# Split attention logits in three of four quarters, one read for projection and direction logits, and another order behind the loop

## What was changed

The keys and the queries of the second attention are split into a rounded half and the rest (GpSimd makes Kbhi and Kblo, ScalarE Q1hi, VectorE Q1lo), and the logits of the first three quarters come from three `f32r` products; the last quarter keeps its plain product. The direction logits' columns are put beside the projection's, so that one read with scale and offset fetches both. Behind the loop, `base_residual(2)` stands behind `margins(2)` and so behind both `last_normalise`, `last_product(2)` stands between the two `last_out1`, two banks are changed, and the `keep_clock` products ahead of `projections(3)` become fewer.

```diff
 # GpSimd
             pool.wait_ge(kb_ok, 1)
+            whole = Kb[:, :, :, :].rearrange("p b i k -> p b (i k)")
+            link(nc.gpsimd.tensor_copy(Kbhi[:, :, :], whole))
             inverse_root(2, 0)
+            nc.gpsimd.tensor_tensor(Kblo[:, :, :], whole, Kbhi[:, :, :].bitcast(fp32), ALU.subtract).then_inc(k1_ok, 1)
+            pool.wait_ge(k1_ok, 1)
 # ScalarE (Q1hi, Q1lo = Zhi, Zlo), called at k == 8 of each unit loop of a quarter m >= 1
+            def q1_high(q):
+                act.wait_ge(q1_rot, q + 1)
+                copy(Q1hi[:, columns_of(q)], Qr[:, 0, :]).then_inc(q1_hi, 1)
 # VectorE: called behind rotate(0) and choose(2, 1), and for p = 1, 2 behind gated(E * m + 1)
+            def q1_low(q):
+                dve.wait_ge(q1_hi, q + 1)
+                nc.vector.tensor_tensor(Q1lo[:, columns_of(q)], Qr[:, 0, :], Q1hi[:, columns_of(q)].bitcast(fp32), ALU.subtract).then_inc(q1_ok, 1)
 # lengths(q): projection and direction logits in one (lg is now a slice of pj)
-                    last = nc.vector.scalar_tensor_tensor(pj[:, t, :], projected(q)[:, k, 0:PROJ], rstd[:, t:t + 1], W1s[:, W1["bp"]], ALU.mult, ALU.add)
+                    last = nc.vector.scalar_tensor_tensor(pj[:, t, :], projected(q)[:, k, 0:PROJ + E1], rstd[:, t:t + 1], W1s[:, W1["bp"]], ALU.mult, ALU.add)
 # choose_one(q)
-                for k in range(TQ):
-                    t = q * TQ + k
-                    last = nc.vector.scalar_tensor_tensor(lg[:, t, :], projected(q)[:, k, PROJ + RSUM:PROJ + RSUM + E1], rstd[:, t:t + 1], offset[:, :], ALU.mult, ALU.add)
-                link(last)
                 link(nc.vector.reduce_max(mx[:, ts], lg[:, ts, :], AX.X))
 # VectorE behind the loop
             lengths(2)
-            base_residual(2)
             choose_one(2)
             last_normalise(0)
             last_normalise(1)
             margins(2)
+            base_residual(2)
             residual1(3)
 # nat1(q), for each of the two tiles
-                    nc.tensor.matmul(to, Qr[:, 0, t * P:(t + 1) * P], Kb[:, b, :, :].rearrange("p i k -> p (i k)"), start=True, stop=False)
+                    if q < NQ - 1:
+                        nc.tensor.matmul(to, Q1hi[:, at], Kbhi[:, b, :], start=True, stop=False)
+                        nc.tensor.matmul(to, Q1hi[:, at], Kblo[:, b, :], start=False, stop=False)
+                        nc.tensor.matmul(to, Q1lo[:, at], Kbhi[:, b, :], start=False, stop=False)
+                    else:
+                        nc.tensor.matmul(to, Qr[:, 0, t * P:(t + 1) * P], Kb[:, b, :, :].rearrange("p i k -> p (i k)"), start=True, stop=False)
 # TensorE behind the loop
             transposes(3, 2)
-            keep_clock(4)
+            keep_clock(3)
             nat1(3)
             projections(2)
-            keep_clock(4)
+            keep_clock(2)
             turn(3, 0)
             turn(3, 1)
-            keep_clock(2)
             last_values(0)
             last_values(1)
             gated_down_rows(2)
-            keep_clock(8)
+            keep_clock(2)
             last_out1(0)
+            last_product(2)
             last_out1(1)
-            last_product(2)
-            keep_clock(2)
             transposes(3, 3)
```

More of the change, by code:

```diff
@@ L51 @@
 W1, W1W = columns(("r", E), ("q", D), ("qrot", D), ("k", D), ("krot", D), ("v", HD1), ("o", D), ("rms", 1),
-                  ("pd", PROJ + RSUM + E1), ("base", D), ("up", D), ("bp", PROJ), ("sim", E1 * PROJ), ("temp", 1))
+                  ("pd", PROJ + E1 + RSUM), ("base", D), ("up", D), ("bp", PROJ + E1), ("sim", E1 * PROJ), ("temp", 1))
 def fused_layers(nc, x, ctx_nat, ctx_t, ctx_4, mask, c0, w0, c1, w1, up_w, down_w, out):
@@ L110, in fused_layers @@
         mnT = sb("mnT", [P, B, KC]); Kr = sb("Kr", [P, 2, B, KC]); Kb = sb("Kb", [P, B, H1, KC])
+        Kbhi = sb("Kbhi", [P, B, H1 * KC], f32r); Kblo = sb("Kblo", [P, B, H1 * KC], f32r)
         V1 = sb("V1", [KC, B, HD1])
@@ L114, in fused_layers @@
         mx1 = sb("mx1", [P, TILES, H1])
+        Q1hi, Q1lo = Zhi, Zlo
         Qr = sb("Qr", [P, 2, SQ]); Pn1 = sb("Pn1", [P, TQ, H1 * KC]); sq = sb("sq", [P, TQ, PROJ])
@@ L118, in fused_layers @@
         OnT1, rs1, gdT = flat[:, 4 * SQ:5 * SQ], flat[:, 5 * SQ:6 * SQ], flat[0:RSUM, 6 * SQ:7 * SQ]
-        pj = sb("pj", [P, TILES, PROJ]); dn = sb("dn", [P, TILES, RSUM])
-        ss = sb("ss", [P, TILES]); rn = sb("rn", [P, TILES]); lg = sb("lg", [P, TILES, E1]); mx = sb("mx", [P, TILES])
+        pj = sb("pj", [P, TILES, PROJ + E1]); dn = sb("dn", [P, TILES, RSUM])
+        ss = sb("ss", [P, TILES]); rn = sb("rn", [P, TILES]); lg = pj[:, :, PROJ:PROJ + E1]; mx = sb("mx", [P, TILES])
         ex = sb("ex", [P, TILES, E1]); lw = sb("lw", [P, TILES]); eq = sb("eq", [P, TILES, E1])
         mean = sb("mean", [P, P]); simq = sb("simq", [P, E1, PROJ]); euler = sb("euler", [P, TQ, E1])
-        simn = sb("simn", [P, E1, PROJ]); sims = sb("sims", [P, E1]); offset = sb("offset", [P, E1]); tscale = sb("tscale", [P, 1])
+        simn = sb("simn", [P, E1, PROJ]); sims = sb("sims", [P, E1]); tscale = sb("tscale", [P, 1])
         ld_x = sems("ld_x"); ld_id = sem("ld_id"); ld_ctx = sem("ld_ctx"); ld_ctx4 = sem("ld_ctx4"); ld_wk = sem("ld_wk"); ld_wq = sem("ld_wq"); ld_wvo = sem("ld_wvo")
@@ L149, in fused_layers @@
         c_ss = sem("c_ss"); c_rms = sem("c_rms"); mn_ok = sem("mn_ok"); mn_ps = sem("mn_ps"); mnt_ok = sem("mnt_ok")
-        kv1_ps = sem("kv1_ps"); kv1_read = sem("kv1_read"); kb_ok = sem("kb_ok"); w1s_ok = sem("w1s_ok"); fill_ok = sem("fill_ok")
-        q1_ps = sem("q1_ps"); q1_rot = sem("q1_rot")
+        kv1_ps = sem("kv1_ps"); kv1_read = sem("kv1_read"); kb_ok = sem("kb_ok"); k1_ok = sem("k1_ok"); w1s_ok = sem("w1s_ok"); fill_ok = sem("fill_ok")
+        q1_ps = sem("q1_ps"); q1_rot = sem("q1_rot"); q1_hi = sem("q1_hi"); q1_ok = sem("q1_ok")
         nat1_ps = sem("nat1_ps"); sub1_ok = sem("sub1_ok"); exp1_ok = sem("exp1_ok")
@@ L173, in fused_layers @@
         PD = (5, 5, 5, 3)
-        GD = (5, 5, 5, 6)
+        GD = (5, 5, 6, 6)
         LAST = (5, 5, 5, 4)
-        UP = (5, 5, 5, 7)
+        UP = (5, 5, 6, 7)
         ROUTES = (slice(0, 2), slice(2, 4), slice(4, 8))
@@ L448, in _ @@
                         zt_copy(2, m - 1)
+                    if k == 8:
+                        q1_high(m - 1)
                     if k == 12:
@@ L653, in directions @@
                 link(nc.vector.tensor_tensor(simq[:, :, :], W1s[:, start:start + PROJ].unsqueeze(1).broadcast_to([P, E1, PROJ]), simn[:, :, :], ALU.mult))
-                link(nc.vector.reduce_sum(W1s[:, W1["pd"].stop - E1:W1["pd"].stop], simq[:, :, :], AX.X))
-                link(nc.vector.tensor_tensor(simq[:, :, :], W1s[:, W1["bp"]].unsqueeze(1).broadcast_to([P, E1, PROJ]), simn[:, :, :], ALU.mult))
-                nc.vector.reduce_sum(offset[:, :], simq[:, :, :], AX.X).then_inc(g_ok, 1)
+                link(nc.vector.reduce_sum(W1s[:, start + PROJ:start + PROJ + E1], simq[:, :, :], AX.X))
+                link(nc.vector.tensor_tensor(simq[:, :, :], W1s[:, W1["bp"].start:W1["bp"].start + PROJ].unsqueeze(1).broadcast_to([P, E1, PROJ]), simn[:, :, :], ALU.mult))
+                nc.vector.reduce_sum(W1s[:, W1["bp"].stop - E1:W1["bp"].stop], simq[:, :, :], AX.X).then_inc(g_ok, 1)
             nc.vector.memset(warm[:, :].bitcast(fp32), 0.0).then_inc(warm_ok, 1)
@@ L795, in lengths @@
                 dve.wait_ge(rstd_ok[q], 3)
+                dve.wait_ge(g_ok, 1)
                 for k in range(TQ):
                     t = q * TQ + k
-                    last = nc.vector.scalar_tensor_tensor(pj[:, t, :], projected(q)[:, k, 0:PROJ], rstd[:, t:t + 1], W1s[:, W1["bp"]], ALU.mult, ALU.add)
+                    last = nc.vector.scalar_tensor_tensor(pj[:, t, :], projected(q)[:, k, 0:PROJ + E1], rstd[:, t:t + 1], W1s[:, W1["bp"]], ALU.mult, ALU.add)
                 link(last)
-                link(nc.vector.tensor_tensor(sq[:, :, :], pj[:, ts, :], pj[:, ts, :], ALU.mult))
+                link(nc.vector.tensor_tensor(sq[:, :, :], pj[:, ts, 0:PROJ], pj[:, ts, 0:PROJ], ALU.mult))
                 link(nc.vector.reduce_sum(ss[:, ts], sq[:, :, :], AX.X))
@@ L806, in choose_one @@
                 ts = quarter(q)
-                dve.wait_ge(g_ok, 1)
-                for k in range(TQ):
-                    t = q * TQ + k
-                    last = nc.vector.scalar_tensor_tensor(lg[:, t, :], projected(q)[:, k, PROJ + RSUM:PROJ + RSUM + E1], rstd[:, t:t + 1], offset[:, :], ALU.mult, ALU.add)
-                link(last)
                 link(nc.vector.reduce_max(mx[:, ts], lg[:, ts, :], AX.X))
@@ L818, in choose_one @@
                 nc.vector.tensor_tensor(dn[:, ts, :].rearrange("p t (e r) -> p t e r", e=E1),
-                                        projected(q)[:, :, PROJ:PROJ + RSUM].rearrange("p t (e r) -> p t e r", e=E1),
+                                        projected(q)[:, :, PROJ + E1:PROJ + E1 + RSUM].rearrange("p t (e r) -> p t e r", e=E1),
```

(21 more changed lines are left out.)

## The computation

```python
# second attention: 4 heads of 32, one key/value head, rotated queries and keys
q = _apply_rope(q, q_pos) * HEAD_DIM ** (-0.5)
k = _apply_rope(k, k_pos)
logits = jnp.einsum('BTKGH,BSKH->BKGTS', q, k)
masked = jnp.where(mem_mask[:, None, None, None, :], logits, MASK_FILL)
probs = jax.nn.softmax(masked, axis=-1)
...
# second feed-forward: a base product and one of four low-rank products, chosen by a normed projection
base = jnp.einsum('bcd,od->bco', x, W)
proj = _l2norm(xf @ Wp.T + bp, axis=1)
logits = proj @ _l2norm(sim, axis=0) * jnp.exp(jnp.minimum(temp, CLAMP_MAX))
lw = jax.nn.softmax(logits, axis=1)
top1 = jnp.argmax(lw, axis=1)
ret = jnp.where(jnp.arange(E)[None, :] == top1[:, None], lw, 0.0)
res = jnp.sum(ret[..., None] * l, axis=2)      # l: x through the down and up products
return base + res
```

## The kernel as it stood

| what | value |
|---|---|
| median of 3 runs | 205.89 us (205.83 to 205.98) |
| the profiled execution's own time | 205.31 us |
| its span in the profile | 203.5 us |
| TensorE (PE) busy | 192.9 us, 95% |
| VectorE (DVE) busy | 130.6 us, 64% |
| ScalarE (ACT) busy | 90.6 us, 44% |
| GpSimd (POOL) busy | 50.1 us, 25% |

### Profiler output for the unedited kernel

The page is one execution under the profiler, slowest core; times in us unless marked ns, Lnnn a source line. Parts: engine busy times, 40 slices in busy tenths (PEclk is TensorE's granted clock), DMA queues, the critical chain, the costliest instruction groups (busy, mean ns, idle before and its releaser), DMA issues.

```text
span 203.5 us, 3832 instructions
## 1 busy us (share of the span) xinstructions
PE 192.9 (95%) x1441; PEld 160.3 (79%) x1441; DVE 130.6 (64%) x422; ACT 90.6 (44%) x150; POOL 50.1 (25%) x58
## 2 busy tenths in 40 slices
PE   7989999988999999999999999999999999999892
PEld 5645654333599999999999899999899999877661
DVE  2799766577897987746453561493381655378884
ACT  2275783773443424352358333339424238803301
POOL 4236897004990202410000020102011003011120
PEclk9999999999999999999999999999999999999999
DMA  5998014100000000000000000000000000000000
GB/s 158 377 386 350 2 55 103 52 0 3 0 0 5 0 0 5 2 3 0 0 3 0 0 3 0 0 0 5 26 3 0 2 3 0 26 0 3 2 26 26
DMA packets 4988, 8.27 MB, mean 41 GB/s; under 512 B 413, under 2 KB 3178, under 8 KB 4714
## 3 DMA queue, kind: packets, MB, share of 16 engines
q1 hardware_dynamic: 4394, 7.33, 10.1%
q10 hardware_dynamic: 576, 0.71, 1.2%
HBM read 7.51 MB, written 0.52 MB: 39 GB/s over the span
## 4 chain that ended last, share of the span: by engine, by line
PE 68%; DVE 5%; issue 1%; ACT 0%; DVEq 0%
PE PS L1238 28%; PE PS L1223 8%; PE PS L1224 7%; PE PS L1227 7%; PE PS L1259 2%; PE PS L1249 2%; PE PS L1330 2%; PE PS L1275 1%; PE PS L985 1%; PE PS L1325 1%; PE PS L1267 1%; PE PS L1306 1%; PE PS L1077 1%; DVE PTs L765 1%; PE PS L1082 1%
## 5 line engine op out<-in xcount | busy, mean ns | idle before, releaser
L395 ACT ACTIVATE H<-PS 128x512 f32<-128x512 f32 x64 | 38.1, 597 | 68.9 <-PE PS L1227 68.6
L1238 PE MATMUL PS<-W2s,H 128*128 128x128 f32 x512 | 68.0, 276 | 0.0
L1238 PEld LDWEIGHTS PS<-W2s,H 128*128 128x128 f32 x512 | 62.8, 191 | 1.9 <-ACT H L395 0.8
L1223 PE MATMUL PS<-Zhi,W1hi 128*128 128x256 f32 x128 | 41.2, 322 | 0.0
L1227 PE MATMUL PS<-Zlo,W1hi 128*128 128x256 f32 x128 | 36.0, 281 | 0.0
L1224 PE MATMUL PS<-Zhi,W1lo 128*128 128x256 f32 x128 | 36.0, 281 | 0.0
L235 POOL TENSOR_TENSOR rstd<-ve,mhalf 128x2 f32<-128x2 f32 x12 | 8.4, 699 | 93.2 <-DVE ve L489 93.2
L740 DVE SCALAR_TENSOR_TENSOR X<-PS,gate,X 128x128 f32<-128x128 f32 x64 | 19.5, 345 | 12.4 <-PE PS L1238 12.0
L1223 PEld LDWEIGHTS PS<-Zhi,W1hi 128*128 128x128 f32 x128 | 24.4, 190 | 1.1 <-issue 0.8
L1224 PEld LDWEIGHTS PS<-Zhi,W1lo 128*128 128x128 f32 x128 | 24.4, 190 | 0.0
L1227 PEld LDWEIGHTS PS<-Zlo,W1hi 128*128 128x128 f32 x128 | 24.1, 188 | 0.0
(11 more groups left out here) (179 smaller groups left out, 297.0 us busy)
## 6 DMA issues: line engine op xcount, KB each, us to landing
Wst<-up SPq DMA_DIRECT2D x8, 256.0 KB, 5.5
W2s<-down SPq DMA_DIRECT2D x2, 1024.0 KB, 11.8
C1s<-c SPq DMA_DIRECT2D x1, 749.0 KB, 7.9
W1s<-w SPq DMA_DIRECT2D x1, 583.0 KB, 9.2
X<-x SPq DMA_DIRECT2D x2, 256.0 KB, 5.0
out<-X SPq DMA_DIRECT2D x4, 128.0 KB, 1.8
C0s<-c ACTq DMA_DIRECT2D x1, 356.0 KB, 6.2
ctx<-ctx SPq DMA_DIRECT2D x1, 308.0 KB, 6.7
```

Source lines behind the costliest of these rows:

```text
L395: nc.scalar.activation(H[:, u % NH, :], PS[:, u % 2, :], ACT.Silu).then_inc(silu_ok, 1)
L1223: nc.tensor.matmul(to, hi, Zhi[:, columns_of(q)], start=(i == 0), stop=False)
L1238: last = nc.tensor.matmul(PS[:, 2 + n % NY, t * P:(t + 1) * P], H[:, u % NH, i * SQ + t * P:i * SQ + (t + 1) * P], W2s[:, e, 2 * pair + i, :],
```

## Timing with the edit

The kernel now needs 0.91% less time.

The changed kernel takes 204.16 us (median of 6 runs, 203.85 to 204.29), against 205.94 us before in the same comparison: a ratio of 0.9909, with a 95% interval of 0.9889 to 0.9928. The profiled execution took 203.85 us, with a span of 202.1 us.

The account below looks back on a forecast made before the run. TensorE was taken to bound the kernel until about 181 us, VectorE behind the loop. Savings of 0.6 + 0.85 + 0.3 = 1.75 us off 205.89 gave about 204.2 us, between 203.5 and 205.1.

Parts of the forecast that it names:

- The logit product in the loop: On TensorE, three 0.14 us products replace one of 0.52; each of six tiles saves 0.10, 0.6 us in all.
- The rounded halves and rests, made on the other engines, are ready in time: The split's added work on ScalarE, VectorE and GpSimd falls in idle time; halves ready before TensorE reaches the product; no cost.
- Up to the last residual: Third quarter behind the loop, VectorE: reads fall away (0.35), base part fills idle time (0.5); some 0.85 us earlier.
- The output product waits behind fills: Third quarter: VectorE idles 0.51 us for the output product, which waits behind fill products; fewer fills ahead of it help.
- The last projection follows the residual: Behind the loop: the last projection moves earlier with the residual, as VectorE ends the third quarter's sum only 0.13 before it.
- The reads in the last quarter: Last quarter's serial path: logit reads (0.34 us, of which 0.3 not overlapped) go, another 0.3 us saved.
- The way to the slower side: Behind the loop: 17 fills instead of 30 drop the clock, doubling roughly 2.5 us of TensorE work; about 206.7 us; slower 0.07.

## Afterwards

### Why the prediction was right, and where its terms were off

The kernel became faster, 204.16 us against 205.94, because 0.57 us of TensorE's work left the loop and 1.04 us left the path behind it (counted from VectorE's last norming reciprocal in the loop to the start of the last sum, `finish(3)`: 22.31 us before, 21.27 after). The prediction was 204.2, from 0.6 in the loop, 0.85 up to the last residual and 0.3 in the last quarter. The total came out, but several of its steps did not measure as put, and that it came so near is partly luck: behind the loop 0.14 us less than forecast up to the last residual and 0.24 lost to the clock stand against 0.20 at the last projection, which the sum put at nothing, and 0.07 more in the last quarter. The traces account for 1.61 us, the medians for 1.78; the start alone scatters by up to 1 us.

- **The logit product in the loop: right.** The prediction took three products of 0.14 us for one of 0.52. Each quarter's two tiles went from 1.32 to 1.13 us, three times 0.19. With the plain logit products alone put back in all quarters the loop took 113.24 us instead of 112.68, and with only the split kept it took 112.67. The Trainium skill, "FP8 and Floating Point Precision", section "TensorE Precision Notes", says that a true fp32 product takes four passes through the array. This trace comes near it: 0.52 us for 308 columns is 3.7 times the 0.14 us of a product of rounded operands.
- **The rounded halves and rests, made on the other engines, are ready in time: right.** In the loop TensorE doesn't wait at the split product, and the loop is as much shorter as the products are.
- **Up to the last residual (`residual1(3)`): 0.85 predicted, 0.71 measured.** The prediction took 0.35 for the direction logits' own reads, which fall away, and 0.5 for the base part (`base_residual(2)`) moving into VectorE's idle wait for the output product. With the reads put back the residual came 0.12 us later, with the base part put back 0.34, and with the fills and TensorE's order put back 0.25. The gain of the reads did reach the norming (`last_normalise`, 0.36 earlier), but 0.26 of it was lost ahead of the base part: that starts 0.33 us behind the margins (`margins(2)`, VectorE's step before it) in the changed kernel and 0.07 behind them with the reads put back. A gap of 0.17, which the trace puts down to "issue", lies in the 0.33; it also makes the base part's move worth less than the 0.51 us of idle time that it fills.
- **The output product waits behind fills: wrong.** The prediction put the 0.51 us wait ahead of the last residual down to fill products ahead of the output product. With the base part put back ahead of the choice and only two fills there instead of eight, VectorE idled the same 0.51 us. The wait is the output product itself, 0.49 us, between the last norming and the residual. What the fewer fills did give, the prediction left out: the products of the values came earlier, so that the norming didn't wait for them. With the fills and TensorE's order put back it began 0.24 us later.
- **The last projection follows the residual: right, and more than that.** The sum held no gain between the two. From the residual to the read of the projection 2.66 us became 2.56, and 2.46 where the clock stayed up.
- **The reads in the last quarter: 0.3 predicted, 0.37 measured** (2.76 us from the projection's read to TensorE's turn of the chosen rows with two reads, 2.39 with one, at the full clock). The prediction took off the time in which the reads overlap the step ahead of them. But the reduction that follows them overlaps that step as well once they are gone: it starts 0.46 us behind the start of that step in the kernel before (197.20 to 197.66) and 0.08 in the changed one (195.97 to 196.05).
- **The way to the slower side, that the granted clock falls and TensorE's remaining 2.5 us take twice as long: it fell, but at a tenth of the price.** In the profiled execution the clock was at 0.50 between 194 and 196 us. In the profile with three more fills in the idle time before, it stayed at 1.00, and the stretch behind the loop took 21.03 us instead of 21.27. So the fall cost 0.24 us: 0.10 at the projection's product and 0.15 where six fills at half rate held up one short product, the turn of the chosen rows. The other slower products ended under VectorE's work, which sets the pace there. Whether the fills kept the clock up isn't shown: it is one profile of each, and the mean granted clock of six executions of the changed kernel lay between 0.987 and 1.000. The Trainium skill, "TensorE: Matmul & The Clock Gate", Part 1, lists two states of the clock, 1.2 and 2.4 GHz. The trace agrees on the levels (0.50 and 1.00).

The sum behind the loop, at the full clock, is 0.71 to the residual, 0.20 from there to the projection's read and 0.37 in the last quarter: 1.28 us, which is 22.31 less 21.03. Less the clock's 0.24 that is the 1.04 of the changed kernel. What makes the gap ahead of the base part stays open. No run isolated it.

### What to carry to other kernels

Where one engine is busy without a gap, the chain's own durations of one operation give the gain of replacing it: 0.6 us were forecast from them here, and 0.57 came. Before a wait is put down to filler work in a queue, look at whether the awaited operation itself is as long as the wait: here 0.49 of 0.51 us were the product, and only other work for the waiting engine could use them. Filler products cost nothing where their engine idles (the last residual came at 14.51 us with and without three of them), but those put back in front of the values, which VectorE waits for, moved that residual by 0.25 us.

### What the runs showed of the hardware

In the profile of the changed kernel TensorE was busy for 0.17 us of the microsecond from 192 to 193, and its granted clock stood at 0.50 between 194 and 196 us, while the products then ran back to back. With three fills in that microsecond it stayed at 1.00. But such idle time doesn't tell by itself when the clock falls. With plain logits in all quarters TensorE was busy for 0.52 us of the microsecond from 192 to 193 and for 0.59 of the next, and the clock stayed at 1.00 up to 199 us. With the base part ahead it was busy for 0.75 and 0.68, and the clock stood at 0.50 from 195 to 197 us. All of this is from one profile of each.

The loop starts up to 1 us earlier or later from one trace to the next: at 65.12 to 66.18 us over the traces of eight kernels that hardly differ ahead of it, while the loop's own length agrees within 0.02 us among six kernels with the split. Differences of a few tenths are read from the stretch, not from the medians.
